# Four order changes in a two-stage Mamba and expert kernel: transposes of gated rows behind the next scores, a projection behind the second matrix, row numbers scaled on ScalarE, block 7's last silu ahead of a normalisation

## The edit

- In the chunk loop `yT(i, c - 1)` goes behind the next chunk's scores; in chunk 3, which has no next scores, it goes from ahead of the matmuls into `Y` to behind them. VectorE's `low_y` moves in the same way, behind the masks.
- In chunk 3 `out_proj(i, 2)` goes from ahead of the 24 `fc2` matmuls to behind them, and the second half of the next block's transposes (`x_to_v(1)`) into their middle. VectorE takes the next block's first `xbd` ahead of `finish_b(i, 2)`.
- The row numbers of the inverse (`val_j[..., 1, :]`) are made by ScalarE with a scale per partition, in four instructions put between its silus, and no longer by GpSimd with a table, which goes away.
- Block 7's second silu goes ahead of `norm_four(4)` on ScalarE, and its two products ahead of `last_adds(4)` on VectorE.

```diff
@@ -635,8 +635,6 @@
                                        xbd[:, c, XB + g * HD:XB + (g + 1) * HD],
                                        xw[:, c % 2, g * JH * HD:(g + 1) * JH * HD], start=True, stop=True)
                     mm.then_inc(inc_done, 1)
-                    if c == CH - 1:
-                        yT(i, c - 1)
                     pe.wait_ge(m_ready, i * 8 + 2 * c + 2)
                     if c > 0:
                         pe.wait_ge(t2_done, i * 4 + c)
...
@@ -647,19 +645,15 @@
                         mm = pe.matmul(Y[:, lo * HD:(lo + n) * HD], M[:, c % 2, h, :],
                                        xdt[:, c % 2, lo * HD:(lo + n) * HD], start=True, stop=True)
                     mm.then_inc(y_done, 1)
+                    if c < CH - 1:
+                        scores(i, c + 1, 0)
+                        scores(i, c + 1, 1)
+                    if c > 0:
+                        yT(i, c - 1)
                     if c == CH - 1 and i < NB - 1:
                         pe.wait_ge(v_ready, i * 4 + 8)
                         pe.wait_ge(s_ready, i * 8 + 8)
                         x_to_v(0, X[1])
-                        out_proj(i, c - 1)
-                        x_to_v(1, X[0])
-                    elif c == CH - 1:
-                        out_proj(i, c - 1)
-                    else:
-                        if c > 0:
-                            yT(i, c - 1)
-                        scores(i, c + 1, 0)
-                        scores(i, c + 1, 1)
                     if i == 0 and c == 0:
                         pe.wait_ge(w2_hi, 2)
                         pe.wait_ge(w2_lo, KF)
...
@@ -671,10 +665,14 @@
                         pe.wait_ge(o_used, i * 4 + c - 1)
                     for k in range(KF):
                         t = slice(c * P, (c + 1) * P)
+                        if c == CH - 1 and i < NB - 1 and k == KF // 2:
+                            pe.wait_ge(ynt_ready, i * 4 + c)
+                            pe.wait_ge(ynl_ready, i * 4 + c)
+                            x_to_v(1, X[0])
                         pe.matmul(OB[c % 2][:, 0:DM], g_hi[:, k, t], fc2_r[:, 0, k, :], start=(k == 0), stop=False)
                         pe.matmul(OB[c % 2][:, 0:DM], g_hi[:, k, t], fc2_r[:, 1, k, :], start=False, stop=False)
                         pe.matmul(OB[c % 2][:, 0:DM], g_lo[:, k, t], fc2_r[:, 0, k, :], start=False, stop=False)
-                    if 0 < c < CH - 1:
+                    if c > 0:
                         out_proj(i, c - 1)
 
                 if i < NB - 1:
...
@@ -1106,18 +1104,16 @@
                         dve.tensor_tensor(S[q, :, g * HD:(g + 1) * HD], S[q, :, g * HD:(g + 1) * HD],
                                           X[1][q, 0:JH * HD].rearrange("p (j d) -> p j d", j=JH),
                                           ALU.add).then_inc(s_ready, 1)
-                    if c == CH - 1:
-                        low_y(i, c - 1)
                     dve.wait_ge(y_done, i * 4 + c + 1)
                     dve.wait_ge(t1_done, i * 4 + c + 1)
                     if c > 0:
                         dve.wait_ge(yg_ready, i * 4 + c)
                     dve.tensor_tensor(t2[:], t1[:], Y[:, :], ALU.add).then_inc(t2_done, 1)
-                    if 0 < c < CH - 1:
-                        low_y(i, c - 1)
                     if c < CH - 1:
                         mask(c + 1, 0)
                         mask(c + 1, 1)
+                    if c > 0:
+                        low_y(i, c - 1)
                     if i == 0 and c == 0:
                         for k in range(DI // P):
                             dve.wait_ge(w2_hi, 3 + k)
...
@@ -1134,9 +1130,10 @@
                     dve.tensor_tensor(wsh[:, 1], w12_sh[:], wsh[:, 0].bitcast(F32), ALU.subtract).then_inc(wsh_lo, 1)
                     normed(1)
                     low(0)
+                if i < NB - 1:
+                    take_xbd(i + 1, 0)
                 finish_b(i, CH - 2)
                 if i < NB - 1:
-                    take_xbd(i + 1, 0)
                     take_xbd(i + 1, 1)
                     dve.wait_ge(hst_ready, i * 2 + 4)
                     split_made(hsT[:], hs_made, i + WEIGHT_SPLITS + 1)
...
@@ -1162,13 +1159,11 @@
             rc = ch
             iota_t = iota[:, 0:NT].unsqueeze(1).broadcast_to([P, 2, NT])
             rc.mark(dve.tensor_copy(iota_b[:], iota))
-            rc.mark(dve.tensor_scalar(val_b[:, 0], iota_t, -1.0, float(NT), ALU.mult, ALU.add))
+            rc.mark(dve.tensor_scalar(val_b[:], iota_t, -1.0, float(NT), ALU.mult, ALU.add))
             rc.link(dve.tensor_reduce(pcol[:, 0:1], cs[:, C_INCL:C_INCL + P], AX_X, ALU.add))
             rc.mark(dve.tensor_scalar(base[:], iota[:, 0:SJ], float(P), pcol[:, 0:1], ALU.mult, ALU.add))
             rc.link(dve.tensor_scalar(pcol[:, 1:2], pcol[:, 0:1], -2.0, 2.0 * P, ALU.mult, ALU.add))
             rc.link(dve.tensor_scalar(pcol[:, 2:3], pcol[:, 1:2], 1.0, None, ALU.add))
-            for k in range(2):
-                rc.mark(dve.tensor_scalar(val_b[:, 1, k, :], iota[:, 0:NT], 0.0, pcol[:, 1 + k:2 + k], ALU.mult, ALU.add))
             rc.wait()
 
             def gate_sh(q, m):
...
@@ -1255,7 +1250,7 @@
                                   iota_b[:, 0:SJ].unsqueeze(1).broadcast_to([P, KT1, SJ]), ALU.is_equal).then_inc(onej_ready, 1)
                 dve.wait_ge(onej_ready, r + 1)
                 dve.tensor_tensor(val_j[:, r % 2, :, 0, :], one_j[:, r % 2],
-                                  val_b[:, 0].rearrange("p k t -> p (k t)")[:, u].unsqueeze(2).broadcast_to([P, KT1, SJ]),
+                                  val_b[:].rearrange("p k t -> p (k t)")[:, u].unsqueeze(2).broadcast_to([P, KT1, SJ]),
                                   ALU.mult).then_inc(vala_ready, 1)
 
             gate_sh(1, 1)
...
@@ -1377,9 +1372,9 @@
             last_adds(3)
             mix(10)
             mix(11)
-            last_adds(4)
             gate_sh(7, 1)
             gate_sh(7, 2)
+            last_adds(4)
             mix(12)
             mix(13)
             last_adds(5)
...
@@ -1538,17 +1533,29 @@
                         act.wait_ge(s_ysd[b], 16 * q)
                     act.activation(yst[:, b, :], OUT[b][:, :], ACT.Copy).then_inc(yst_ready, 1)
 
+            def times_row(r):
+
+                pk = pcol[:, 1 + r * KT1 // NT:2 + r * KT1 // NT]
+                act.wait_ge(onej_ready, r + 1)
+                if r >= 2:
+                    act.wait_ge(inv_done, r - 1)
+                act.activation(val_j[:, r % 2, :, 1, :], one_j[:, r % 2], ACT.Copy, scale=pk).then_inc(valb_ready, 1)
+
             silu_sh(0, 0)
             silu_sh(0, 1)
             silu_sh(1, 0)
             store_sh(0)
             silu_sh(1, 1)
+            times_row(0)
             silu_sh(2, 0)
             store_sh(1)
+            times_row(1)
             silu_sh(2, 1)
             silu_sh(3, 0)
+            times_row(2)
             store_sh(2)
             silu_sh(3, 1)
+            times_row(3)
 
             def silu(a, n):
                 act.wait_ge(h12_done, n)
...
@@ -1619,9 +1626,9 @@
             silu_sh(7, 0)
             norm_four(3)
             squares(18, 19, 20, 21)
+            silu_sh(7, 1)
             norm_four(4)
             squares(22, 23)
-            silu_sh(7, 1)
             squares(24, 25)
             norm_four(5)
             squares(26, 27, 28, 29)
...
@@ -1734,19 +1741,6 @@
 
             second_scales(NB, pn.link)
 
-
-            def times_row(r):
-
-                u = slice(r * KT1, (r + 1) * KT1)
-                pool.wait_ge(onej_ready, r + 1)
-                if r >= 2:
-                    pool.wait_ge(inv_done, r - 1)
-                pool.tensor_tensor(val_j[:, r % 2, :, 1, :], one_j[:, r % 2],
-                                   val_b[:, 1].rearrange("p k t -> p (k t)")[:, u].unsqueeze(2).broadcast_to([P, KT1, SJ]),
-                                   ALU.mult).then_inc(valb_ready, 1)
-
-            for r in range(2 * NT // KT1):
-                times_row(r)
 
             def column(table, n):
                 return bass.IndirectOffsetOnAxis(ap=table[:, n:n + 1].bitcast(U32), axis=0)
```

More of the change, by code:

```diff
@@ L266, in build @@
         iota_b = sr("iota_b", [P, P], BF16)
-        val_b = sr("val_b", [P, 2, 2, NT], BF16)
+        val_b = sr("val_b", [P, 2, NT], BF16)
         dst = one_j[:].rearrange("p a k j -> p (a k j)").bitcast(F32)[:, 0:4 * SJ].rearrange("p (q j) -> p q j", q=4)
```

## What the kernel has to compute

```python
# stage 1, for each of 2 sequences of 2048 rows
hs = layernorm(layernorm(x)) * ln_w + ln_b
z, xb, B, C, dt = split(hs @ W_in)
state = state * exp(dt * A) + (dt * xb) outer B
y = state . C + D * xb
yg = y * silu(z)
yn = yg * rsqrt(mean(yg * yg) + eps) * norm_w
attn = yn @ W_out
mlp = gelu(hs @ fc1 + fc1_b) @ fc2 + fc2_b
x = x + layernorm(attn + mlp + layernorm(x))
# stage 2
xf = layernorm(x)
p, e = top_k(softmax(xf @ gate_w.T), 2)
y = sum of p * ((silu(xf @ w1[e].T) * (xf @ w2[e].T)) @ w3[e].T)
sh = (silu(xf @ sw1.T) * (xf @ sw2.T)) @ sw3.T
x = x + layernorm(y + sh)
```

## The kernel as it stood

| | us |
|---|---|
| time, median of 3 (lowest to highest) | 925.42 (925.12 to 927.03) |
| profiled execution, its span | 923.89, 922.0 |
| TensorE matmuls busy | 860.7 (93%) |
| VectorE busy | 629.4 (68%) |
| GpSimd busy | 557.5 (60%) |
| ScalarE busy | 413.9 (45%) |
| the chain that ended last: TensorE, GpSimd, VectorE | 49%, 17%, 15% |

### One profiled run, no edit

One profiled execution on the slowest core, in us unless ns is written; L12 is line 12 of the kernel. 1 busy time (PEld: TensorE's weight loads), 2 busy tenths in 40 slices (PEclk: granted clock), 3 DMA queues, 4 the chain that ended last, 5 costly groups with the idle time before them and its releaser, 6 DMA issues.

```text
span 922.0 us, 14573 instructions
## 1 busy us (share of the span) xinstructions
PE 860.7 (93%) x4920; PEld 677.9 (74%) x4921; DVE 629.4 (68%) x1365; ACT 413.9 (45%) x833; POOL 557.5 (60%) x699
## 2 busy tenths in 40 slices
PE   3899999999999999999999999799789999999993
PEld 2668778778878878878877877678667777777782
DVE  4997877876876886886886886988713333233686
ACT  2753653653653553553553552561123333333355
POOL 2288298288288298298298278302457777776243
PEclk9999999999999999999999999999999999999997
DMA  7000100100100100100000032250433223232784
GB/s 265 1 1 1 47 1 1 47 1 1 47 1 1 47 1 2 46 1 1 1 1 1 1 114 72 91 133 23 171 103 103 102 102 103 102 102 92 236 264 162
DMA packets 40713, 59.73 MB, mean 65 GB/s; under 512 B 4631, under 2 KB 31095, under 8 KB 40399
## 3 DMA queue, kind: packets, MB, share of 16 engines
q1 hardware_dynamic: 31003, 36.18, 12.2%
q0 software_dynamic: 6816, 18.62, 6.1%
q10 hardware_dynamic: 2836, 4.18, 1.3%
HBM read 36.55 MB, written 22.41 MB: 64 GB/s over the span
## 4 chain that ended last, share of the span: by engine, by line
PE 49%; POOL 17%; DVE 15%; issue 5%; ACT 5%; DMA 1%; SPq 0%; POOLq 0%; DVEq 0%; ACTq 0%
PE W L785 9%; PE W L496 4%; PE W L498 4%; PE W L497 4%; POOL yg L1727 3%; POOL dx L1723 3%; PE O L825 3%; PE Y L825 3%; PE X L489 3%; DVE g_lo L1090 2%; ACT ygn L1494 2%; PE I L758 2%; POOL xdt L1686 2%; POOL S L1713 2%; POOL dx L1716 2%
## 5 line engine op out<-in xcount | busy, mean ns | idle before, releaser
L785 PE MATMUL W<-w_s,he_sh 128*128 x284 | 96.0, 460 | 1.7 <-ACT he_sh L1564 1.7
L1068 DVE TENSOR_TENSOR_SCAN mid<-X,ident 128x512 f32<-128x512 f32 x64 | 77.7, 1221 | 19.5 <-PE X L614 19.1
L1770 POOL DMA_INDIRECT routed_y<-ob,sidx x71 | 70.1, 987 | 29.8 <-issue 18.0
L1494 ACT ACTIVATE ygn<-yg 128x512 f32<-128x512 f32 x32 | 20.2, 631 | 148.8 <-POOL yg L1727 148.8
L1756 POOL DMA_INDIRECT xl<-normed_x,gidx x71 | 69.8, 983 | 25.0 <-issue 19.8
L1295 DVE TENSOR_TENSOR he_sh<-he_sh,W 128x176 f32<-128x176 f32 x71 | 24.0, 338 | 86.6 <-ACT he_sh L1555 78.3
L496 PE MATMUL W<-split_h,split_w 128*128 128x512 f32 x176 | 80.6, 458 | 0.0
L1555 ACT ACTIVATE he_sh<-W 128x176 f32<-128x176 f32 x71 | 22.5, 317 | 112.4 <-PE W L785 112.4
L498 PE MATMUL W<-split_h,split_w 128*128 128x512 f32 x176 | 69.4, 394 | 0.0
L785 PEld LDWEIGHTS W<-w_s,he_sh 128*128 128x128 f32 x284 | 53.6, 190 | 21.2 <-issue 2.4
L497 PE MATMUL W<-split_h,split_w 128*128 128x512 f32 x176 | 69.0, 392 | 0.0
(11 more groups left out here) (319 smaller groups left out, 2684.5 us busy)
## 6 DMA issues: line engine op xcount, KB each, us to landing
yl<-routed_y SPq DMA_DIRECT2D x32, 256.0 KB, 3.8
xa<-x SPq DMA_DIRECT2D x8, 512.0 KB, 4.0
w_s<-w SPq DMA_DIRECT2D x1, 2816.0 KB, 10.7
mixed_x<-xa SPq DMA_DIRECT2D x5, 512.0 KB, 2.9
xa_rest<-mixed_x SPq DMA_DIRECT2D x5, 512.0 KB, 6.2
out<-xa_rest SPq DMA_DIRECT2D x20, 128.0 KB, 3.2
normed_x<-v SPq DMA_DIRECT2D x4, 512.0 KB, 3.3
normed_x<-hs_sh SPq DMA_DIRECT2D x4, 512.0 KB, 2.9
```

The costliest lines, as they stand in the source:

```text
L785: mm = pe.matmul(bk[:, 0:w], xT[:, k, :], w12_s[:, k, cols], start=(k == 0), stop=(k == KD - 1))
L1068: dve.tensor_tensor_scan(L[:, h, :], X[(h + 1) % 2][:, :], ident4[:, :, :].rearrange("p c t -> p (c t)"), 0.0, ALU.mult, ALU.add).then_inc ...
L1770: pool.indirect_dma_start(yr_dram, column(sidx, n), ob[:, n % 4, :], None).then_inc(s_sc[n % 4], 16)
```

## A guess before measuring

TensorE was taken to set the pace in stage 1. A 5.4 us loss in seven blocks less gains of 0.7 (last block), 3.0 (inverse) and 2.5 us (end) gave -0.8 us: 924.8 us, range 919.5 to 930.5 us.

## Measured

Run time went up by 0.93%.

The changed kernel took 934.59 us (median of 4 runs, 931.82 to 935.97) against 925.27 us before: a ratio of 1.0093, 95% interval 1.0073 to 1.0112. It is slower by 9.3 us. The profiled execution took 931.82 us with a span of 930.0 us (before 923.89 and 922.0).

What follows compares the result with a forecast made beforehand.

Steps and rivals of the forecast that it cites:

- The mechanism I named for stage 1: Chunk 3: projection of chunk 2 behind fc2 delays GpSimd's finish, rr, ygn and transposes; TensorE waits about 2.2 us.
- four terms of the sum: Whole kernel: 5.4 us lost in seven blocks, gains of 0.7 last block, 3.0 inverse, 2.5 end; sum -0.8 us.
- The way to slower that I had named: Late mixing meets its next wait, tail gives nothing, block's end costs 1 us: 930 us; chance of slower 0.29.
- the first seven blocks: Stage 1: 0.7 to 0.8 us lost in each of seven blocks, about 5.4 us.
- the last block: Stage 1's last block, without a next one, gains about 0.7 us.
- the inverse: Two waits for GpSimd's row numbers, 2.8 us, should vanish; list and gathers start some 3 us earlier.
- the last stretch: Kernel's end: VectorE's 0.91 us silu wait goes, 0.88 us for output matmuls shrinks; 2.5 us gained with second output half.
- 1.5 us a block: Stage 1: TensorE's two waits per block for gated rows, 12.1 us in 16, go away, saving 1.5 us each block.
- the 0.7 to 0.8 us of my sum: Each of seven blocks: about 2.2 us wait against 1.5 us saved, a net loss of 0.7 to 0.8 us.

Runs made afterwards that it cites:

- the second stage's parts alone: Kernel before with row numbers on ScalarE and block 7's silu and products moved, stage 1 as before: 921.98 us, ratio 0.9965.

## Looking back

### Why the prediction was wrong

I forecast 924.8 us, no change that counts; it took 934.59 us, 9.3 us slower than before. The mechanism I named for stage 1 was there, and it is the main cause, but four terms of the sum were wrong, all to the fast side, and the clock was in none of them. The way to slower that I had named (a tail that gives nothing, and 1 us lost at each block's end: 930 us) is the one that came, with 1.30 us a block.

In the two profiled executions, 8.0 us apart, the first seven blocks lost 9.9 us (forecast 5.4), 1.75 us of it by the clock; the last block lost 0.2 us (forecast 0.7 gained), the inverse gained 2.3 us (forecast 3.0) and the last stretch lost 0.35 us (forecast 2.5 gained). The rest, 0.1 us gained, is 1.5 us lost and 1.6 us gained around the start of the second stage. Two slips of arithmetic were small: 2.2 less 1.5 us in seven blocks is 4.9 us and not 5.4 us, and 925.4 less 0.8 us is 924.6 us and not 924.8 us.

**The main cause, seen but sold too cheap.** The projection of chunk 2 was put behind the `fc2` matmuls of chunk 3. GpSimd runs the finish of chunk 2 ahead of chunk 3's `rr`, so `rr`, the gated rows and the chunk-3 transposes all wait for that projection. I said that TensorE would wait 2.2 us there; it waited 2.06 us. Two runs show that this is the cause. With the projection moved alone, the kernel took 947.65 us against 924.78 us: the same wait of 2.06 us in a block, and the 1.5 us of waits for gated rows still there. In the changed kernel, with nothing but GpSimd's finish put behind `rr`, that wait was gone, and the time fell from 9.3 us above the kernel before (934.59 against 925.27 us) to 1.2 us below it (923.62 against 924.78 us). The Trainium skill, PSUM — Partial Sum Buffer, "Engine vs sequencer instructions", says that the queues of ScalarE, VectorE and GpSimd are strictly first in, first out; the trace agrees: GpSimd was idle for 3.16 us although `rr`'s input, the sum of squares, had been ready at 161.9 us and it next began work at 164.32 us, on the finish.

**The step that failed: what the removed waits give.** I counted all of the 1.5 us a block that TensorE had waited for gated rows (12.1 us in 16 waits) as saved. But GpSimd paces these chunks. Its `rr` of chunks 0, 1 and 2 came 8.5 us and 9.5 us apart in the kernel before (the first three lines) and in the changed one (the last three), with TensorE's waits there or not; each time it sat idle ahead of `rr` for 0.84 us, for ScalarE's sum of squares of its own product, and hardly at all otherwise:

```profile
206.56 0.56 POOL L1732 TENSOR_TENSOR rr<-rr,nhalf 128x1 f32<-128x1 f32 x1
...
215.06 0.56 POOL L1732 TENSOR_TENSOR rr<-rr,nhalf 128x1 f32<-128x1 f32 x1
...
224.59 0.56 POOL L1732 TENSOR_TENSOR rr<-rr,nhalf 128x1 f32<-128x1 f32 x1
...
137.09 0.56 POOL L1739 TENSOR_TENSOR rr<-rr,nhalf 128x1 f32<-128x1 f32 x1
...
145.57 0.56 POOL L1739 TENSOR_TENSOR rr<-rr,nhalf 128x1 f32<-128x1 f32 x1
...
155.08 0.55 POOL L1739 TENSOR_TENSOR rr<-rr,nhalf 128x1 f32<-128x1 f32 x1
```

TensorE ran on to the next thing that hangs on GpSimd: the first transposes of the next block need a bank that VectorE frees with its addition into S, which follows GpSimd's scaling of S, which follows `rr` of chunk 2. They waited 0.66 us in each of seven blocks (4.6 us in all). So of the 1.5 us only some 0.8 us was saved, and a block lost 71.11 - 69.81 = 1.30 us, not the 0.7 to 0.8 us of my sum. With chunk 3 as before and chunks 1 and 2 changed, the kernel took 924.42 us: the wait taken out of chunk 1 came back in chunk 3, where it grew from 1.06 to 1.7 or 1.8 us, and the block stayed at 69.8 us in four of six cases; in the other two, where the clock fell behind that wait, it took 71.4 and 71.5 us.

**Not in the sum at all: the clock.** Behind one of the 2.06 us waits, and behind the last block's 4.9 us, TensorE's granted clock fell from 1.00 to a mean of 0.55 and 0.63 over the next 4 us; the first cost 1.75 us (a block of 72.84 us and not 71.1 us), and 1.5 us were lost in the stretch that begins with the second. The changed kernel's execution also kept its clock where the one before lost it: behind the inverse, 1.00 (671 to 681 us) against 0.64 (666.0 to 670.8 us), worth 1.6 us. I count that as luck: with the second stage's parts alone, the same instructions ran at 0.83 (662 to 672 us) and the 1.6 us were not there. In the last block of the kernel before, the clock stayed at 1.00 behind a wait of 2.92 us, and I counted no such loss. The three other runs of the changed kernel took 2.2 to 4.2 us longer, at a mean clock of 0.983 to 0.985 against 0.987; that more blocks lost the clock in them is likely, but no trace shows it.

**The last block gained nothing.** I gave it 0.7 us; its chunk-3 transposes came 0.16 us later relative to the block before than they had. Its wait grew from 2.9 to 4.9 us, and took back what was saved in its chunks.

**The inverse, right in kind, a little too large.** I said 3.0 us from the row numbers on ScalarE. It was 2.3 us: 13.84 us from the third one-hot to the last inverse before, 11.51 us after. The fourth of ScalarE's multiplications came late, since it stands behind a silu and two stores that wait for a DMA, and TensorE waited 0.7 us for it. With the second stage's parts alone the kernel took 921.98 us, 2.8 us faster (ratio 0.9965).

**The last stretch, 2.5 us that do not exist.** VectorE's waits of 0.91 and 0.88 us did go. But from the last matmul of the routed experts to the end it took 68.55 us after (861.45 to 930.0) and 68.2 us before (853.80 to 922.0). By the trace that stretch is paced by a ring, though no run changed the ring itself: ScalarE's squares of the last tiles stand behind its normalisation of the group before, GpSimd makes the scales from them, for which ScalarE sits idle for 3.0 us, and ScalarE normalises again. The last two normalisations start 5.87 us apart after (919.06, 924.93) and 6.18 us before. VectorE now waits there instead, for ScalarE's normalisations: 3.97 us and not 3.41 us ahead of its last four additions.

### What to carry to other kernels

When an operation is moved later on the busiest engine, follow its result through every other engine's program order, to the first instruction there that stands behind its reader without needing it: the cost sits there, and moving that reader (two lines here, 10.5 us) may be all that the change lacks. A wait that is removed from one engine is saved time only if the engine that paced it also comes earlier; look for the next instruction that hangs on the same pacer before you count it. Idle time is no gain either where a ring between other engines sets the end.

### What the runs showed of the hardware

- The clock behind a wait is not the same from one time to the next: seven waits of 2.06 us in the changed kernel, one of them followed by a slow stretch (four matmuls in 3.40 us and not 1.88 us); in the kernel with chunk 3 as before, two of six block lengths, with waits of 1.7 to 1.8 us in each, were 1.6 to 1.7 us longer. In the kernel before, none of the six block lengths between the first seven blocks, with waits of up to 1.06 us, was longer than 69.85 us. Unchanged code differs too: behind the last block's wait of 2.92 or 2.93 us the granted clock was 1.00 in the kernel before and 0.72 (584 to 590 us) in the kernel with the second stage's parts alone, where stage 1 is the same.
- VectorE's comparison for a one-hot (128x2048, bf16, two inputs in SBUF) took 3.60 and 4.20 us where GpSimd was multiplying when it started, and 2.28 or 2.29 us in the two other cases of the kernel before and in every case after, when ScalarE did that multiplication. The Trainium skill, GPSIMD Engine Reference, "Specifications", says that GpSimd shares its SBUF interfaces with VectorE and contends with VectorE instructions that have two SBUF inputs; the trace agrees for the comparison, but VectorE's own multiplication (128x1152, bf16, two inputs in SBUF), which started 0.05 us ahead of GpSimd's, took 1.36 us beside it and without it. ScalarE's multiplication took 1.26 us, GpSimd's 3.28 us.
